# Attention and routing stage: norm scales computed in other places, group by group and in pairs, with x loaded first and the scores ahead of the row transposes

### Which function is being tuned?

```python
# B = 32 sequences, S = 128, D = 128; 8 experts, F = 512
scores = einsum('bqd,bkd->bqk', layernorm(x), ctx) / sqrt(D)
scores = where(mask, -1e9, scores)
att = einsum('bqk,bkd->bqd', softmax(scores), ctx)
att = einsum('bdl,ol->bdo', swapaxes(att, -1, -2), W_merge) + b_merge
x = x + tanh(g_xattn[0]) * att
h = layernorm(x).reshape(4096, D)
probs = softmax(h @ Wr)
e = argmax(probs)                                  # one expert for each token
y = gelu(h @ W1[e] + b1[e], approximate=False) @ W2[e] + b2[e]
x = x + tanh(g_ffn[0]) * (max(probs) * y)
```

### Which lines change?

Five things are changed, all in the first part. The scale of group 0 is computed on ScalarE (`Ln`, then `Exp`), those of groups 1, 2 and 3 singly on GpSimd, those of groups 4 and 5 as one pair and those of 6 and 7 as another (`QSETS`); the first pair is computed ahead of the first scatter, the second behind the second group's scatters. VectorE norms two of the four blocks of groups 0 and 1 (`norm_half`). The loads of x come earlier in the list, in other pieces, and the gates and the first two masks are loaded from ScalarE's queue. The loop's first two iterations are written out in another order, and `shift_q` stands elsewhere: behind `row_max(i)` for i of 2 and 3, and near the end of iteration 4. In the loop TensorE computes `scores(i + 1)` ahead of `turn_x1(i - 1)` and not behind it.

```diff
+XLOADS = [(0, 1), (1, 2), (2, 4), (4, 6), (6, 8)]
+QSETS = [(0, 1), (1, 2), (2, 3), (3, 4), (4, 6), (6, 8)]
...
@@ gpsimd
-            def rstd_q(g):
+            def rstd_q(k):
+                first, end = QSETS[k]
+                bs = slice(G * first, G * end)
+                pool.wait_ge(aggr1, end)
...
-            for g in range(NG - 1):
-                rstd_q(g)
-                if g == 1:
-                    merge_bias()
-                if g == 2:
-                    first_indirect()
-                mask_bias(g)
+            mask_bias(0)
+            mask_bias(1)
+            rstd_q(1)
+            merge_bias()
+            rstd_q(2)
+            mask_bias(2)
+            rstd_q(3)
+            mask_bias(3)
+            first_indirect()
+            mask_bias(4)
+            mask_bias(5)
+            rstd_q(4)
             for g in range(NG):
                 scatter(g)
                 if g == 0:
-                    rstd_q(NG - 1)
-                    mask_bias(NG - 1)
+                    mask_bias(6)
+                if g == 1:
+                    rstd_q(5)
+                    mask_bias(7)
@@ scalar
             def norm_q(g, js=range(G)):
-                sc.wait_ge(shift1, g + 1)
+                sc.wait_ge(shift1, qset_of(g) + 1)
...
+            def rstd_first():
+                sc.wait_ge(aggr1, 1)
+                nc.scalar.activation(ve1[:, 0:G], ag1[:, 0:G, 1], ACT.Ln, bias=epsd[:, 0:1],
+                                     scale=float(D)).then_inc(log1, 1)
+                sc.wait_ge(log1, 1)
+                nc.scalar.activation(r1[:, 0:G], ve1[:, 0:G], ACT.Exp, scale=-0.5).then_inc(rstd0, 1)
...
+            for i in range(2, NG + 2):
+                if i == 2:
+                    mix_copy(1)
                 if i + 1 < NG:
                     norm_q(i + 1, range(0, G // 2))
-                if 2 <= i:
+                if 2 < i:
                     x1_copy(i - 2)
                 if i + 1 < NG:
                     norm_q(i + 1, range(G // 2, G))
-                if 2 <= i:
-                    rstd_h(i - 2)
-                if 1 <= i < NG + 1:
+                rstd_h(i - 2)
+                if 2 < i < NG + 1:
                     mix_copy(i - 1)
...
@@ vector
+            def norm_half(g):
+                for j in range(G // 2, G):
+                    b = G * g + j
+                    nc.vector.tensor_scalar(qn[:, g % 2, D * j:D * j + D], xs[:, b, :], ag1[:, b, 0:1], r1[:, b:b + 1],
+                                            ALU.subtract, ALU.mult).then_inc(normed0, 1)
...
+            row_max(1)
+            shift_q(2)
+            residual(0)
+            stats_of(3)
+            invert_sums(1)
+            merge_weights(1)
+            stats_of(4)
+            stats_h(0)
+            aggregate_h(0)
...
-            for i in range(NG + 2):
+            for i in range(2, NG + 2):
                 if i < NG:
                     row_max(i)
-                for g in ((3,), (4, 5), (6,), (7,))[i] if i < 4 else ():
-                    stats_q(g)
-                    aggregate_q(g)
+                if i <= 3:
+                    shift_q(i + 1)
...
                 if i < NG:
                     merge_weights(i)
+                for g in ((5,), (6, 7))[i - 2] if i < 4 else ():
+                    stats_of(g)
...
-                if i + 3 < NG:
-                    shift_q(i + 3)
-                if 2 <= i:
-                    gate(i - 2)
+                sum_exps(i - 2)
+                invert_exps(i - 2)
+                if i == 4:
+                    shift_q(5)
+                gate(i - 2)
@@ tensor
-            for i in range(NG + 3):
-                if i < NG:
-                    scores(i)
...
+            for i in range(2, NG + 3):
...
                 if i + 1 < NG:
                     masks(i + 1)
-                if 1 <= i < NG + 1:
+                if i + 1 < NG:
+                    scores(i + 1)
+                if i < NG + 1:
                     turn_x1(i - 1)
```

More of the change, by code:

```diff
@@ L98, in build @@
         first_w = sb("first_w", [P, G, E])
-        half = sb("half", [P, G])
+        half = sb("half", [P, 2 * G])
+        epsd = sb("epsd", [P, 1])
         t_f = sb("t_f", [P, RB * STEP])
@@ L205, in build @@
         dn_ps = [bank[7], bank[5], bank[6]]
-        x_in = [sem(f"x_in{i}") for i in range(len(LOADS))]
+        x_in = [sem(f"x_in{i}") for i in range(len(XLOADS))]
         ct_in = [sem(f"ct_in{i}") for i in range(len(LOADS))]
@@ L218, in build @@
         pool_const = sem("pool_const")
+        ident_up = sem("ident_up")
         consts = sem("consts")
@@ L227, in build @@
         var1 = sem("var1")
+        log1 = sem("log1")
+        rstd0 = sem("rstd0")
         rstd1 = sem("rstd1")
         shift1 = sem("shift1")
+        normed0 = sem("normed0")
         normed1 = sem("normed1")
@@ L285, in load_of, with xload_of, qset_of @@
             return next(i for i, (a, b) in enumerate(LOADS) if a <= g < b)
+        def xload_of(g):
+            return next(i for i, (a, c) in enumerate(XLOADS) if a <= g < c)
+        def qset_of(g):
+            return next(i for i, (a, c) in enumerate(QSETS) if a <= g < c)
         def row_of(s):
@@ L297, in load_in, with load_x @@
                 bs = slice(LOADS[i][0] * G, LOADS[i][1] * G)
-                dst, src, done = {"x": (xs, x, x_in), "mask": (mk, mask, mk_in), "ct": (ct, ctx_t, ct_in),
-                                  "cn": (cn, ctx_n, cn_in)}[what]
+                dst, src, done = {"mask": (mk, mask, mk_in), "ct": (ct, ctx_t, ct_in), "cn": (cn, ctx_n, cn_in)}[what]
                 sp.dma_start(dst[:, bs, :], src[:, bs, :]).then_inc(done[i], 16)
[L302 to L305, removed]
+            def load_x(i):
+                bs = slice(XLOADS[i][0] * G, XLOADS[i][1] * G)
+                sp.dma_start(xs[:, bs, :], x[:, bs, :]).then_inc(x_in[i], 16)
+            load_x(0)
+            load_x(1)
             load_in("ct", 0)
             sp.dma_start(wm_wr_sb[:, :], wm_wr).then_inc(small_in, 16)
-            for what, i in [("x", 2), ("mask", 1), ("ct", 1), ("cn", 0), ("x", 3), ("cn", 1), ("mask", 2), ("ct", 2),
-                            ("mask", 3), ("cn", 2), ("ct", 3), ("cn", 3)]:
+            load_x(2)
+            load_in("cn", 0)
+            load_in("ct", 1)
+            load_x(3)
+            for what, i in [("cn", 1), ("mask", 2), ("ct", 2), ("cn", 2)]:
+                load_in(what, i)
+            load_x(4)
+            for what, i in [("mask", 3), ("ct", 3), ("cn", 3)]:
                 load_in(what, i)
@@ L343, in _ @@
         def _(pool):
-            nc.gpsimd.memset(zrow[:, :], 0.0)
             nc.gpsimd.memset(ident[:, :], 0.0)
             nc.gpsimd.memset(ident_b[:, :], 0.0)
+            nc.gpsimd.memset(eps[:, :], EPS)
+            nc.gpsimd.memset(epsd[:, :], EPS * D)
             nc.gpsimd.memset(ones_b[:, :], 1.0)
+            nc.gpsimd.memset(zrow[:, :], 0.0)
             nc.gpsimd.memset(before[:, :], 1.0)
@@ L351, in _ @@
             nc.gpsimd.memset(zero8[:, :], 0.0)
-            nc.gpsimd.memset(eps[:, :], EPS)
             nc.gpsimd.memset(mean_w[:, :], 1.0 / D)
@@ L362, in _ @@
             nc.gpsimd.affine_select(out=upto[:, :], in_=upto[:, :], compare_op=ALU.is_ge, fill=0.0,
-                                    base=0, pattern=[[-1, P]], channel_multiplier=1)
+                                    base=0, pattern=[[-1, P]], channel_multiplier=1).then_inc(ident_up, 1)
             def count_up(to, pattern, base, channel_multiplier):
@@ L382, in mask_bias @@
                                         MASKED / 2, 2.0, ALU.mult, ALU.mult).then_inc(mask_up, 1)
-            def rstd_q(g):
-                bs = slice(G * g, G * g + G)
-                pool.wait_ge(aggr1, g + 1)
+            def rstd_q(k):
+                first, end = QSETS[k]
+                bs = slice(G * first, G * end)
+                pool.wait_ge(aggr1, end)
                 nc.gpsimd.tensor_scalar(ve1[:, bs], ag1[:, bs, 1], EPS, float(D), ALU.add, ALU.mult).then_inc(var1, 1)
-                pool.wait_ge(var1, g + 1)
-                nc.gpsimd.tensor_tensor(r1[:, bs], ve1[:, bs], half[:, :], ALU.pow).then_inc(rstd1, 1)
+                pool.wait_ge(var1, k)
+                nc.gpsimd.tensor_tensor(r1[:, bs], ve1[:, bs], half[:, 0:G * (end - first)], ALU.pow).then_inc(rstd1, 1)
             table_end = pool.to_reg(E * REGION - 1)
@@ L512, in route_exp @@
                 nc.scalar.activation(lex[:, g % 2, :, :], lshr[:, g % 2, :, :], ACT.Exp).then_inc(rexp_up, 1)
+            def rstd_first():
[4 more added lines that the diff above has]
+                nc.scalar.activation(r1[:, 0:G], ve1[:, 0:G], ACT.Exp, scale=-0.5).then_inc(rstd0, 1)
+            nc.scalar.dma_start(gates_b_sb[:, :], gates_b.partition_broadcast(P)).then_inc(gates_in, 16)
+            nc.scalar.dma_start(mk[:, 0:G, :], mask[:, 0:G, :]).then_inc(mk_in[0], 16)
+            nc.scalar.dma_start(mk[:, G:2 * G, :], mask[:, G:2 * G, :]).then_inc(mk_in[1], 16)
```

(141 more changed lines are left out.)

### What does the profiler show before the change?

How to read it: one execution, slowest core, us unless ns; L and a number is a source line. 1 busy time by engine, 2 the same in 40 slices (tenths; PEclk the granted TensorE clock), 3 DMA queues, 4 the chain that set the end, 5 groups by cost and what they waited for, 6 DMA issues and landing times. The chain is left out here.

```text
span 151.7 us, 4096 instructions
## 1 busy us (share of the span) xinstructions
PE 129.6 (85%) x1077; PEld 119.8 (79%) x1077; DVE 117.7 (78%) x542; ACT 112.3 (74%) x382; POOL 94.3 (62%) x129
## 2 busy tenths in 40 slices
PE   0887839989999989515999999999999999999990
PEld 0254539888889877414999999999999999999980
DVE  0757397899889899969998978878888888888620
ACT  3586576898999674334778888888888888888750
POOL 7788674347877777778732865555555555555563
PEclk9999986999999999975599999999999999999999
DMA  3899999995111111116431322222222222210100
GB/s 116 253 347 406 427 435 433 439 342 110 41 55 41 51 59 54 56 57 142 111 75 58 86 77 73 71 73 74 59 69 67 66 72 64 71 36 18 35 27 5
DMA packets 12006, 19.54 MB, mean 129 GB/s; under 512 B 2225, under 2 KB 8884, under 8 KB 11344
## 3 DMA queue, kind: packets, MB, share of 16 engines
q1 hardware_dynamic: 9680, 14.92, 29.8%
q0 software_dynamic: 2304, 4.37, 8.7%
HBM read 14.36 MB, written 5.37 MB: 130 GB/s over the span
## 5 line engine op out<-in xcount | busy, mean ns | idle before, releaser
L447 POOL DMA_INDIRECT out<-ob,oidx x39 | 39.3, 1007 | 34.1 <-DVE ob L855 32.9
L568 ACT ACTIVATE act<-bank,w1s 128x128 f32<-128x128 f32 x156 | 44.6, 369 | 10.9 <-PE bank L1115 10.9
L1115 PE MATMUL bank<-htt,w1s 128*128 128x128 f32 x312 | 43.0, 283 | 0.0
L1128 PE MATMUL bank<-w2s,act 128*128 128x128 f32 x312 | 42.2, 279 | 0.3 <-ACT act L568 0.3
L411 POOL DMA_INDIRECT table<-rows,slot x32 | 32.7, 1021 | 13.4 <-issue 12.8
L1115 PEld LDWEIGHTS bank<-htt,w1s 128*128 128x128 f32 x312 | 39.6, 199 | 0.0
L1128 PEld LDWEIGHTS bank<-w2s,act 128*128 128x128 f32 x312 | 38.8, 196 | 0.5 <-ACT act L568 0.5
L837 DVE COPY w1s<-w 128x516 f32 x39 | 18.2, 467 | 10.2 <-ACT act L568 8.3
L552 ACT ACTIVATE hln<-hx 128x128 f32<-128x128 f32 x39 | 19.7, 506 | 1.4 <-DMA hx<-table 1.4
L841 DVE COPY w2s<-w 128x512 f32 x39 | 18.9, 485 | 0.0
L855 DVE SCALAR_TENSOR_TENSOR ob<-bank,gp,xz 128x128 f32<-128x128 f32 x39 | 13.3, 340 | 4.2 <-PE bank L1128 4.2
(11 more groups left out here) (136 smaller groups left out, 207.3 us busy)
## 6 DMA issues: line engine op xcount, KB each, us to landing
hx<-table SPq DMA_DIRECT2D x39, 67.0 KB, 2.2
w<-in_w SPq DMA_DIRECT2D x1, 2064.0 KB, 18.3
w<-in_w SPq DMA_DIRECT2D x1, 2048.0 KB, 22.1
xs<-in_x SPq DMA_DIRECT2D x1, 1024.0 KB, 9.0
ct<-in_ctx_t SPq DMA_DIRECT2D x1, 1024.0 KB, 12.1
cn<-in_ctx_n SPq DMA_DIRECT2D x1, 1024.0 KB, 14.0
out<-ob,oidx POOLq DMA_INDIRECT x39, 2.3
table<-zrow SPq DMA_DIRECT2D x1, 536.0 KB, 26.1
```

The lines of the kernel that those rows point to most:

```text
L447: nc.gpsimd.indirect_dma_start(out=out, out_offset=bass.IndirectOffsetOnAxis(ap=oidx[u][:, 0:1].bitcast(U32), axis=0), in_=ob[u][:, :], in ...
L568: last = nc.scalar.activation(act[u][:, cs], up_ps[u][:, cs], ACT.Gelu, bias=w1s[u][:, F + c:F + c + 1])
L1115: last = nc.tensor.matmul(up_ps[u][:, cs], w1s[u][:, cs], htt[u][:, :], start=True, stop=True)
L1128: last = nc.tensor.matmul(dn_ps[u][:, 0:D], act[u][:, cs], w2s[s % STEP][:, cs], start=(c == 0), stop=(c == FC - 1))
```

### How long did it take before?

| | |
|---|---|
| time, median of 3 | 152.69 us (152.52 to 155.22) |
| profiled execution, its time / its span | 153.42 us / 151.7 us |
| granted TensorE clock, mean over the span | 0.954 |
| busy: PE / VectorE / ScalarE / GpSimd | 129.6 / 117.7 / 112.3 / 94.3 us |
| first row maximum of the attention (group 0) | starts at 11.09 us |
| residual sum of group 0 / of group 7 | starts at 20.71 / 61.55 us |
| first scatter of GpSimd | 32.02 us |
| first expert tile's transpose on TensorE | 69.94 us |
| 20 to 25 us: PE busy, granted clock | 3.58 us, 0.67 |
| 35 to 40 us: PE / VectorE / ScalarE / GpSimd busy | 4.84 / 4.20 / 4.63 / 4.17 us |
| 80 to 145 us: PE busy | 65.00 us |

### What was expected?

Expert tiles keep TensorE full, so the end moves with their start, set by the ScalarE/VectorE loop; -1.4 + 2 + 6 + 1.5 + 2 = +10, less a little slack, gave 162.0 us, range 157.5 to 165.5.

### Faster or slower?

The kernel now needs 9.2% more time.

The changed kernel takes 167.19 us (median of 4, 165.39 to 167.47) against 152.80 us: ratio 1.092, 95% interval 1.083 to 1.102. It is 14.4 us slower. The profiled execution has a span of 165.4 us where the kernel before had 151.7.

A forecast was written before the change was run, and what follows sets the result against it.

The forecast's parts named there:

- late shifts make ScalarE and VectorE run in series: Loop over groups: ScalarE's norm waits for a shift behind VectorE's row maximum; iteration 3 takes 11.9 us for 5.6.
- start of iteration 2: Before the loop's row maximum 2: group 0's scale and shared norms bring it from 24.06 to about 22.7, -1.4 us.
- iteration 2 in series (shift of group 3): Loop iteration 2: ScalarE and VectorE run in series as in iteration 3, taking two us more.
- iteration 3 in series (shift of groups 4 and 5): Loop iteration 3: row maximum and shift 0.9, ScalarE 5.0, VectorE's tail 3.5 plus two statistics at 1.25 each; +6 us.
- iteration 4, shift of groups 6 and 7 behind the scatters: End of iteration 4: VectorE waits about 1.5 us for GpSimd's pair scale, behind four scatters at 1.27 each.
- iteration 5 in series: Loop iteration 5: ScalarE and VectorE again run in series, costing 2 us more.
- slack that the loop would regain: Loop as a whole: a little slack regained, taken off the sum of +10 us.
- scores ahead of the row transposes are worth nothing either way: TensorE's loop order: scores first fill a gap of 0.4 us but delay the row copy, worth nothing either way.
- the forecast's other side: VectorE reaches the shifts in time, start's gain and filled gaps stay: 149.5 us; chance of over 2% faster 0.08.

### Why was the prediction right in direction and too low in size?

**Main cause: the norm of the next group, ScalarE's first step in an iteration of the loop over the groups, now waits for a shift that VectorE makes late.** The changed kernel takes 167.19 us, the one before 152.80. With only the scales and shifts of groups 3 to 7 made early again, and everything else of the change kept, the kernel took 154.33 us, so 12.9 of the 14.4 us are theirs. The wait of the norms for the shift grew from 2.2 to 13.0 us in the trace, and is gone for those groups in that run. Every engine works its list in order, so a wait at the head of ScalarE's list holds the row copy, the router's deviation, the mix copy and the softmax behind it. The Trainium skill says the same (PSUM — Partial Sum Buffer, section Engine vs sequencer instructions: the queues of ScalarE, VectorE and GpSimd are strict FIFO), and the trace agrees: ScalarE did nothing from 28.3 to 33.7 us while the row transposes of group 1, which ended at 30.5 us on TensorE, were ready to be copied.

**The forecast was 162.0 us in a range of 157.5 to 165.5, slower.** The direction, the cause (late shifts make ScalarE and VectorE run in series) and the three places (the norms of groups 3, 4 and 6, in iterations 2, 3 and 5) were right. The range missed because the terms of the sum were mis-sized, all but that of iteration 3 by 0.4 to 1.6 us to the low side; the largest was the wait for the shift of groups 6 and 7, forecast at 1.5 us and measured at 3.08. An iteration i holds the softmax of group i and is counted here from one row maximum of VectorE to the next. By term, in us:

| term | forecast | measured | why |
|---|---|---|---|
| start of iteration 2 | -1.4 | -0.75 | the first row maximum came 1.07 sooner and not about 2 (x for group 0 landed at 4.10 us, before at 3.61); between the second and the third passed 7.45 where it had been 6.31, and the scores of group 2 waited 0.77 for the copy of q in it |
| iteration 2 in series (shift of group 3) | +2 | +2.56 | the residual waited 1.30 for merges that TensorE ran at its low clock; 1.2 of the 2.56 are the clock's, as shown below |
| iteration 3 in series (shift of groups 4 and 5) | +6 | +6.11 | the total as forecast, its parts not |
| iteration 4, shift of groups 6 and 7 behind the scatters | +1.5 | +3.08 | VectorE waited 2.69: first scatter 0.8 after the gate, one of them 1.30 long, the power 1.67 for eight columns where it is 1.04 for four |
| iteration 5 in series | +2 | +2.44 | |
| slack that the loop would regain | about -0.8 | +0.36 | none came back: iteration 6 and what follows it were 0.15 and 0.21 longer |
| sum | 9.3 | 13.8 | |

**That iteration 3 came out as forecast is in part luck.** The forecast added 0.9 us for row maximum and shift, 5.0 for ScalarE from the norm to the end of its softmax, and 6.0 for VectorE's tail with two groups of statistics. ScalarE's softmax did end early, at 38.1 us and 4.4 behind the start of the norm, but VectorE's tail did not wait for it alone. It begins with the residual sum, which waited for TensorE's merges. Timeline of VectorE after:

```profile
39.42 0.69 DVE L698 TENSOR_TENSOR rows<-bank,xs 128x512 f32<-128x512 f32 x1 [1.90 <-PE bank L1077]
```

From the row maximum to the norm passed 0.8 us, from the norm to the residual 5.7, from there to the next row maximum 5.5. The road over TensorE, which the forecast put at nothing, and a tail that was shorter than forecast nearly cancel.

**The step that was left out is TensorE's clock.** The sum has no term for it. But engines that run in series leave TensorE idle, and behind each gap of 2 us and more between iterations 2 and 5 of this trace it ran slowly. Stretches of the trace after (us; busy time of PE, PEld, DVE, ACT, POOL with instructions; granted clock; DMA share; GB/s):

```profile
31.50:35.00 3.50, 0.00 (x0) 0.00 (x0) 2.09 (x13) 1.31 (x4) 2.86 (x3) 1.00 0.79 233
35.00:39.40 4.40, 4.31 (x28) 4.13 (x29) 1.03 (x7) 4.37 (x18) 3.44 (x4) 0.61 0.18 58
...
```

```profile
51.50:54.50 3.00, 0.00 (x0) 0.00 (x0) 1.27 (x3) 1.23 (x3) 2.16 (x2) 1.00 0.08 26
54.50:59.00 4.50, 4.33 (x31) 3.81 (x32) 1.49 (x8) 4.47 (x18) 3.52 (x4) 0.69 0.16 49
```

TensorE stands still in the first line of each pair, and in the second its mean granted clock is 0.61 and 0.69, that is mostly 1.2 GHz and not 2.4. The eight merge matmuls of one iteration show what that costs. Timeline of TensorE, before (iteration 3) and after (iterations 2 and 3):

```profile
32.46 1.05 PE L1006 MATMUL bank<-ms,cn 128*128 128x128 f32 x8
```

```profile
26.63 1.92 PE L1077 MATMUL bank<-ms,cn 128*128 128x128 f32 x8
...
37.54 1.84 PE L1077 MATMUL bank<-ms,cn 128*128 128x128 f32 x8
```

That is 0.8 to 0.9 us more for one step that the residual, and behind it VectorE's whole tail, waits for. The Trainium skill states that an idle TensorE falls to 1.2 GHz and a busy one is let back to 2.4 (TensorE: Matmul & The Clock Gate, section What's actually happening); the trace agrees, with 0.61 behind 3.5 us without a matmul.

For iteration 2 two profiles give the price. With only the scale and shift of groups 6 and 7 moved, iteration 2 is untouched, and TensorE has the same gaps in it (1.35, 0.77 and 0.86 us), but in that profile its clock stayed full (1.00 at 25 to 30 us, against 0.66). Timelines of TensorE and VectorE, merges and residual of iteration 2, that run first, the changed kernel second:

```profile
26.02 1.05 PE L1077 MATMUL bank<-ms,cn 128*128 128x128 f32 x8
...
27.11 0.69 DVE L698 TENSOR_TENSOR rows<-bank,xs 128x512 f32<-128x512 f32 x1
```

```profile
28.58 0.69 DVE L698 TENSOR_TENSOR rows<-bank,xs 128x512 f32<-128x512 f32 x1 [1.30 <-PE bank L1077]
```

The iteration lasted 8.42 us there and 9.59 in the changed kernel. So of its +2.56 us 1.2 are the clock and 1.4 the series, for which the forecast had 2. For iterations 3 to 5 no run held the clock while the late shifts stayed, and its share there stays open. Up to 65 us the kernel before has one such stretch (clock 0.67 at 20 to 25 us), the one after has four (0.66 at 25 to 30, 35 to 40, 45 to 50 and 55 to 60 us).

**The scale of groups 6 and 7 behind four scatters was the most undersized term.** With only the scale and shift of these groups made ahead of group 1's scatters, the kernel took 160.75 us, 6.4 less; iterations 4 and 5 fell from 8.76 and 8.01 to 5.05 and 6.12 us, 5.6 in all. The forecast gave the two 3.5 us. With only group 4's made early it took 162.86 us, 4.3 less, with iteration 3 at 7.89 us.

**That scores ahead of the row transposes are worth nothing either way was right, as far as the runs resolve it.** With only that order undone the kernel took 167.66 us; with the shifts early and the order undone 154.36 (kernel before on that chip 152.42), against 154.33 (153.07) with the order kept. The order makes ScalarE wait longer for the transposes (8.5 against 5.3 us), but with it undone ScalarE waits 2.1 us more one step later, for VectorE's aggregation.

**The start's gain was real and small, and the forecast's other side would not have held either.** The first row maximum comes at 10.02 us instead of 11.09, the second at 15.86 instead of 17.75, but the third only 0.75 us sooner, and none of it reaches the end: even with the shifts early, where the third comes 0.9 us sooner (23.15), the kernel was 0.85% slower than before (interval 0.5 to 1.2%). For shifts that come in time the forecast gave 149.5 us; the kernel with the shifts early is that case in effect, and took 154.33. There the iteration that holds the statistics of two groups lasts 7.40 us where it was 5.90. That this placing of the statistics, or the clock (0.91 at 25 to 45 us where it was 1.00), is what the last 1.3 us are, was not tried.

**A late shift is enough to make the wait.** In the kernel before with nothing but the shifts of groups 4 and 5 moved behind the fourth row maximum, ScalarE waited 3.79 us ahead of the norm of group 4, and iteration 3 lasted 9.20 us where it was 5.90. It took 155.53 us in its one execution, beside a median of 153.07 and a highest time of 155.12 for the kernel before. So the place of the shift, an instruction of some 0.15 us, makes the wait; the loss in time is shown by its trace and not by one time.

### What carries over to other kernels?

When two engines run a loop overlapped, find the small instruction that joins them and count how many iterations ahead of its reader it stands; an operation that VectorE issues behind iteration i's first step cannot feed ScalarE's first step of the same iteration without running both in series (5.9 us became 12.0). Before a producer is moved, write down when its reader could have started, not only when the producer's engine has time, and look at what a FIFO holds behind both: here one shift held ScalarE 5.4 us, and one power behind four scatters held it 5.5 us. When a sum contains new idle time of TensorE, price the matmuls behind each gap also at the low clock, by a row that shows them there, and widen the range to that side.

### What was not expected of the hardware?

The power of GpSimd over 128x8 elements took 1.67 us, over 128x4 elements 1.02 to 1.06 us in nearly all calls (1.33 in one): a pair is cheaper than two calls, but comes 0.6 us later than the first of them. The granted clock fell behind each of the long gaps of TensorE in iterations 2 to 5 (3.67 us idle ahead of 35.09 us, 0.61 in the stretch behind it), so that a stall on ScalarE slowed TensorE too. But the length of a gap did not decide it: the same step, the scores of group 2 in the kernel before, took 1.92 us behind a gap of 3.03 us in one profile, and in that of the kernel with the two late shifts, which is the same up to there, 1.06 us behind a gap of 3.30 us.
